# Layer-norm transitions of an eight-stage transformer kernel: statistics and most norms on ScalarE, first products in another order

## What was changed

In the six transitions that end in the common tail (to stages 1, 3, 4, 5, 6 and 7), the last addition of each batch also sums the new x along the features (accum_out). ScalarE squares 512 times the deviation from the mean and sums that, batch by batch, in place of the DVE's two batch-norm instructions. The DVE makes the inverse root from these sums and one more small operation, the shift. Six of the eight norms go to ScalarE as x times scale plus shift; batches 4 and 6 stay on the DVE. ScalarE's deviations, norms and high parts are interleaved in one fixed order. The first product of a stage (low-rank, q, or the gelu stage's first) does its eight matmuls with the high part of x first, waiting for the high parts of its half alone, and its four with the low part after a wait for these. In the gelu stage the product of the first half now stands before the turns of the second half.

```diff
+        def pe_project_fresh(pe, n, w, slot, half, last=True):
+            done = 8 * ln_no(n) + BH * (half + 1)
+            act_half = lambda part, c: xnT[:, part, c, half * HALF:(half + 1) * HALF]
+            pe.wait_ge(ln_high, done)
+            for part in range(2):
+                for c in range(DC):
+                    pe.matmul(proj[half][:, :], w[:, slot, part, c * P:(c + 1) * P], act_half(0, c),
+                              start=part == 0 and c == 0, stop=False)
+            pe.wait_ge(ln_low, done)
+            for c in range(DC):
+                mm = pe.matmul(proj[half][:, :], w[:, slot, 0, c * P:(c + 1) * P], act_half(1, c), start=False,
+                               stop=last and c == DC - 1)
+            return mm
...
         def dve_ln_rstd(dve, n, half):
...
+            if n in BN_STAGES:
+                dve.tensor_scalar(nw_v[:, cols], moments[:, cols, 1], EPS, None, ALU.add).then_inc(ln_rstd, 1)
+            else:
+                dve.tensor_scalar(nw_v[:, cols], sqdev[:, cols], 1.0 / D ** 3, EPS, ALU.mult, ALU.add).then_inc(ln_rstd, 1)
             dve.wait_ge(ln_rstd, 2 * n + half + 1)
             dve_rsqrt(dve, rstd[:, cols], nw_v[:, cols], nw_t[:, cols], ln_shifted, ln_newton, ln_calls[0])
             ln_calls[0] += 1
+            if n not in BN_STAGES:
+                dve.scalar_tensor_tensor(recentre[:, cols], sumx[:, cols], -1.0 / D, rstd[:, cols], ALU.mult, ALU.mult)\
+                   .then_inc(ln_rms, 1)
...
+        NORMED_DVE = (4, 6)
+        NORMED_ACT = (0, 1, 2, 3, 5, 7)
...
+        def dve_add_sum(dve, b, bank):
+            return dve.scalar_tensor_tensor(x[:, b, :], bank, 1.0, x[:, b, :], ALU.mult, ALU.add, accum_out=sumx[:, b:b + 1])
+
+        def act_ln_deviations(act, n, b):
+            act.wait_ge(ln_moments, 8 * n + b - 1)
+            unused = (sq[:, 0:2 * D].rearrange("p (i d) -> p i d", i=2) if n == 6 else ptbuf)[:, b % 2, :]
+            act.activation(unused, x[:, b, :], ACT.Square, scale=-float(D), bias=sumx[:, b:b + 1],
+                           accum_out=sqdev[:, b:b + 1]).then_inc(ln_moments, 1)
...
+        def act_ln_norm(act, n, b):
+            act.wait_ge(ln_rms, centred(n, b // BH))
+            if b >= BH:
+                act.wait_ge(ln_full, 8 * ln_no(n) + b - 3)
+            act.activation(normed[b % 4], x[:, b, :], ACT.Identity, scale=rstd[:, b:b + 1], bias=recentre[:, b:b + 1])\
+               .then_inc(ln_act_normed, 1)
...
-            pe.wait_ge(ln_low, 8 * ln_no(A.stage) + BH * (half + 1))
-            pe_project(pe, w_kv, 1, xnT, half).then_inc(A.events["pfull", half], 1)
+            pe_project_fresh(pe, A.stage, w_kv, 1, half).then_inc(A.events["pfull", half], 1)
...
+        def first_gelu_product(pe, half):
+            if half == 0:
+                F3.events.wait(pe, "split", F3.tile(0, 0, 0) + 1)
+            pe_project_fresh(pe, F3.stage, w_in, 0, half).then_inc(F3.events["pfull", half], 1)
...
         def pe_tail(pe, n, out_of):
...
+            if F3.stage == n:
+                first_gelu_product(pe, 0)
...
-        def act_tail(act, n):
+        def act_tail(act, n, wait_added):
...
-            for b in range(BH):
-                act_ln_high(act, n, b)
-            for what in "kv":
-                first_take(act, True, n, what)
+            for b in range(BH + 1):
+                deviations(b)
+            act_ln_norm(act, n, 0)
+            act_ln_norm(act, n, 1)
+            act_ln_high(act, n, 0)
+            deviations(5)
+            act_ln_high(act, n, 1)
+            act_ln_norm(act, n, 2)
+            deviations(6)
+            act_ln_norm(act, n, 3)
+            act_ln_high(act, n, 2)
+            deviations(7)
+            act_ln_high(act, n, 3)
+            first_take(act, True, n, "k")
             for F in (F0, F1):
                 if F.stage == n:
                     take_low_rank(act, F, 0)
+            act_ln_norm(act, n, 5)
+            act_ln_norm(act, n, 7)
+            first_take(act, True, n, "v")
             for b in range(BH, B):
                 act_ln_high(act, n, b)
...
         def dve_tail(dve, n, add_of):
...
+            for b in range(BH + 1):
                 add_of(b)
...
+            dve_ln_rstd(dve, n, 0)
+            add_of(5)
+            add_of(6)
+            dve_ln_low(dve, n, 0)
+            add_of(7)
+            for b in range(1, BH):
                 dve_ln_low(dve, n, b)
             dve_ln_rstd(dve, n, 1)
+            dve_ln_norm(dve, n, 4)
+            dve_ln_norm(dve, n, 6)
+            first_take(dve, False, n, "k")
+            first_take(dve, False, n, "v")
+            for b in range(4, B):
+                dve_ln_low(dve, n, b)
```

More of the change, by code:

```diff
@@ L298, in build @@
         rstd = sb("rstd", [P, B])
+        sumx = sb("sumx", [P, B])
+        sqdev = sb("sqdev", [P, B])
+        recentre = sb("recentre", [P, B])
         rrms = sb("rrms", [P, B])
@@ L433, in ln_no @@
             return LN_STAGES.index(n)
+        BN_STAGES = [0, 2]
         def dve_ln_stats(dve, n, b):
             dve.bn_stats(stats[:, b, :], x[:, b, :]).then_inc(ln_stats, 1)
-            dve.wait_ge(ln_stats, 8 * n + b + 1)
+            dve.wait_ge(ln_stats, 8 * BN_STAGES.index(n) + b + 1)
             dve.bn_aggr(moments[:, b, :], stats[:, b, :]).then_inc(ln_moments, 1)
@@ L444, in dve_ln_rstd @@
             dve.wait_ge(ln_moments, 8 * n + half * BH + BH)
-            dve.tensor_scalar(nw_v[:, cols], moments[:, cols, 1], EPS, None, ALU.add).then_inc(ln_rstd, 1)
+            if n in BN_STAGES:
+                dve.tensor_scalar(nw_v[:, cols], moments[:, cols, 1], EPS, None, ALU.add).then_inc(ln_rstd, 1)
+            else:
+                dve.tensor_scalar(nw_v[:, cols], sqdev[:, cols], 1.0 / D ** 3, EPS, ALU.mult, ALU.add).then_inc(ln_rstd, 1)
             dve.wait_ge(ln_rstd, 2 * n + half + 1)
@@ L448, in dve_ln_rstd @@
             ln_calls[0] += 1
-        def dve_ln_norm(dve, n, b):
[L451 to L456, removed]
+            if n not in BN_STAGES:
+                dve.scalar_tensor_tensor(recentre[:, cols], sumx[:, cols], -1.0 / D, rstd[:, cols], ALU.mult, ALU.mult)\
+                   .then_inc(ln_rms, 1)
@@ new lines, in centred, with dve_count, act_count @@
+        def centred(n, half):
+            return 7 + 2 * (ln_no(n) - 1) + half + 1
+        NORMED_DVE = (4, 6)
+        NORMED_ACT = (0, 1, 2, 3, 5, 7)
+        def dve_count(n, b):
+            return 8 + 2 * (ln_no(n) - 1) + NORMED_DVE.index(b) + 1
+        def act_count(n, b):
+            return 4 + 6 * (ln_no(n) - 1) + NORMED_ACT.index(b) + 1
+        def dve_add_sum(dve, b, bank):
+            return dve.scalar_tensor_tensor(x[:, b, :], bank, 1.0, x[:, b, :], ALU.mult, ALU.add, accum_out=sumx[:, b:b + 1])
@@ new lines, in act_ln_deviations @@
+        def act_ln_deviations(act, n, b):
[3 more added lines that the diff above has]
+                           accum_out=sqdev[:, b:b + 1]).then_inc(ln_moments, 1)
+        def dve_ln_norm(dve, n, b):
+            dve.wait_ge(ln_full, 8 * ln_no(n) + b - 3)
+            dve.wait_ge(ln_rms, centred(n, 1))
+            dve.tensor_scalar(normed[b % 4], x[:, b, :], rstd[:, b:b + 1], recentre[:, b:b + 1], ALU.mult, ALU.add)\
+               .then_inc(ln_normed, 1)
@@ L458, in pe_ln_turn @@
+        def act_ln_norm(act, n, b):
[4 more added lines that the diff above has]
+               .then_inc(ln_act_normed, 1)
         def pe_ln_turn(pe, n, b):
             m = ln_no(n)
-            pe.wait_ge(ln_normed, 8 * m + b + 1)
+            if b in NORMED_DVE:
+                pe.wait_ge(ln_normed, dve_count(n, b))
+            else:
+                pe.wait_ge(ln_act_normed, act_count(n, b))
@@ L530, in first_take, with deviations @@
                     take_projection(engine, on_act, A, 0, 0, what)
-        def act_tail(act, n):
+        def act_tail(act, n, wait_added):
             if n not in LN_STAGES:
                 return
-            for b in range(BH):
-                act_ln_high(act, n, b)
-            for what in "kv":
-                first_take(act, True, n, what)
+            def deviations(b):
+                wait_added(b)
+                act_ln_deviations(act, n, b)
+            for b in range(BH + 1):
[12 more added lines that the diff above has]
+            first_take(act, True, n, "k")
             for F in (F0, F1):
@@ L545, in dve_tail @@
         def dve_tail(dve, n, add_of):
-            turned = n in LN_STAGES
-            early = BH
-            for b in range(B):
+            for b in range(BH + 1):
                 add_of(b)
[L552 to L564, removed]
             if n > 7:
+                for b in range(BH + 1, B):
+                    add_of(b)
                 return
-            for b in range(2, BH if turned else 2):
+            dve_ln_rstd(dve, n, 0)
[4 more added lines that the diff above has]
+            for b in range(1, BH):
                 dve_ln_low(dve, n, b)
             dve_ln_rstd(dve, n, 1)
[L570 to L576, removed]
```

(35 more changed lines are left out.)

## What the kernel has to compute

```python
def _layernorm(x, axis=-1, eps=1e-05):
    m = jnp.mean(x, axis=axis, keepdims=True)
    v = jnp.var(x, axis=axis, keepdims=True)
    return (x - m) / jnp.sqrt(v + eps)
...
    x = x + _L0_xattn_ref(_layernorm(x, axis=-1), ctx_4096, ...)   # stage 0: 32 heads of 128
    x = x + _L0_ffn_ref(_layernorm(x, axis=-1), ...)               # stage 1: silu, low-rank additions
    x = x + _L1_xattn_ref(_layernorm(x, axis=-1), ctx_4096, ...)   # stage 2: small heads on patches
    x = x + _L1_ffn_ref(_layernorm(x, axis=-1), ...)               # stage 3: one of 32 rows picked per block
    x = x + _L2_xattn_ref(_layernorm(x, axis=-1), ctx_4096, ...)   # stage 4: 32 heads, 8 of keys, normed q and k
    x = x + _L2_ffn_ref(_layernorm(x, axis=-1), ...)               # stage 5: mixture of 8 low-rank experts
    x = x + _L3_xattn_ref(_layernorm(x, axis=-1), ctx_4096, ...)   # stage 6: 32 heads, 8 of keys, biases
    x = x + _L3_ffn_ref(_layernorm(x, axis=-1), ...)               # stage 7: gelu
    return x
```

## The kernel as it stood

| | before |
|---|---|
| median of 3 runs | 3104.26 us (3103.8 to 3109.13) |
| profiled execution: its own time, its span | 3107.48 us, 3105.7 us |
| TensorE matmul busy | 2946.2 us, 95% |
| DVE busy | 1775.8 us, 57% |
| ScalarE busy | 1046.8 us, 34% |
| GpSimd busy | 984.4 us, 32% |
| chain that ended last | PE 83%, DVE 10%, ACT 3%, issue 2% |

### Profiler output for the unedited kernel

How to read it: one execution, slowest core, us unless ns; L and a number is a source line. 1 busy time by engine, 2 the same in 40 slices (tenths; PEclk the granted TensorE clock), 3 DMA queues, 4 the chain that set the end, 5 groups by cost and what they waited for, 6 DMA issues and landing times.

```text
span 3105.7 us, 47797 instructions
## 1 busy us (share of the span) xinstructions
PE 2946.2 (95%) x16224; PEld 2496.9 (80%) x16224; DVE 1775.8 (57%) x3586; ACT 1046.8 (34%) x3482; POOL 984.4 (32%) x836
## 2 busy tenths in 40 slices
PE   7999999999989989899989999999899999999899
PEld 6888888888868857678778888888678888888687
DVE  6544444454552268878856666666764445444744
ACT  4222222222222237522144444444313333333332
POOL 4333333333222246433332223322213333332121
PEclk9999999999999989899999999999999999999999
DMA  3111111111111010011110011100011111110111
GB/s 119 41 47 40 46 33 49 32 40 46 36 48 48 26 42 29 26 35 34 39 35 28 28 34 34 34 29 22 25 41 38 41 37 34 34 34 21 44 45 47
DMA packets 68564, 119.73 MB, mean 39 GB/s; under 512 B 8682, under 2 KB 14186, under 8 KB 68066
## 3 DMA queue, kind: packets, MB, share of 16 engines
q1 hardware_dynamic: 68450, 118.26, 12.6%
HBM read 116.06 MB, written 2.10 MB: 38 GB/s over the span
## 4 chain that ended last, share of the span: by engine, by line
PE 83%; DVE 10%; ACT 3%; issue 2%; POOL 0%; DMA 0%; DVEq 0%; SPq 0%; ACTq 0%; POOLq 0%
PE proj L387 39%; PE outp L387 22%; PE heado L875 6%; PE score L842 4%; PE turn L862 3%; PE score L387 2%; DVE stats L437 1%; PE outp L1766 1%; PE score L1351 1%; DVE x L1140 1%; DVE xnT L480 1%; ACT sq L970 1%; ACT tbuf L982 1%; PE heado L1766 1%; ACT acts L1003 1%
## 5 line engine op out<-in xcount | busy, mean ns | idle before, releaser
L387 PE MATMUL outp<-w_out,acts 128*128 128x512 f32 x3288 | 842.3, 401 | 21.0 <-DVE x L1140 12.5
L387 PE MATMUL proj<-xnT,w_in 128*128 128x512 f32 x3288 | 787.3, 395 | 6.7 <-DVE xnT L480 2.6
L387 PEld LDWEIGHTS proj<-xnT,w_in 128*128 128x128 f32 x3288 | 616.3, 190 | 138.3 <-issue 4.1
L387 PEld LDWEIGHTS outp<-w_out,acts 128*128 128x128 f32 x3288 | 597.1, 189 | 148.5 <-DVE x L1140 17.9
L387 PE MATMUL proj<-ctxT,w_kv 128*128 128x512 f32 x1536 | 370.3, 397 | 25.0 <-POOL w_kv L623 18.3
L1140 DVE TENSOR_TENSOR x<-x,outp 128x512 f32<-128x512 f32 x384 | 261.0, 685 | 190.0 <-PE outp L387 187.9
L621 POOL TENSOR_TENSOR w_out<-ring,consts 128x512 fp32r<-128x512 f32 x96 | 102.0, 1062 | 840.3 <-PE outp L387 840.3
L387 PEld LDWEIGHTS proj<-ctxT,w_kv 128*128 128x128 f32 x1536 | 286.5, 189 | 91.2 <-issue 20.5
L925 DVE COPY big<-proj 128x512 f32<-128x512 f32 x136 | 93.7, 689 | 354.9 <-PE proj L387 354.7
L621 POOL TENSOR_TENSOR w_kv<-ring,consts 128x512 fp32r<-128x512 f32 x93 | 96.9, 1042 | 469.7 <-DMA ring<-in_L_wk 446.6
L1164 DVE TENSOR_TENSOR acts<-heado,acts 128x512 fp32r<-128x512 f32 x192 | 132.8, 692 | 174.1 <-ACT acts L1003 174.1
(11 more groups left out here) (280 smaller groups left out, 4031.7 us busy)
## 6 DMA issues: line engine op xcount, KB each, us to landing
ring<-in_L_wq SPq DMA_DIRECT2D x96, 256.0 KB, 2.7
ring<-in_L_wo SPq DMA_DIRECT2D x96, 256.0 KB, 2.7
ring<-in_F_in SPq DMA_DIRECT2D x52, 256.0 KB, 2.6
ring<-in_L_wk SPq DMA_DIRECT2D x48, 256.0 KB, 2.7
ring<-in_L_wv SPq DMA_DIRECT2D x48, 256.0 KB, 3.3
ring<-in_F_out SPq DMA_DIRECT2D x41, 256.0 KB, 2.7
x<-in_x SPq DMA_DIRECT2D x2, 1024.0 KB, 8.1
big<-in_ctxT SPq DMA_DIRECT2D x4, 512.0 KB, 7.7
```

The lines of the kernel that those rows point to most:

```text
L387: mm = pe.matmul(bank_ap, w_ap(a, c), rhs(b, c), start=first and c == 0 and n == 0, stop=last and c == chunks - 1 and n == len(PASSES) - 1)
```

## Expected

TensorE, busy 95% of the span, bounds the kernel; the DVE limits the six transitions. Gains of 7 + 4 + 2.5 + 7 = 20.5 us, about 21 us, give 3083 us, range 3066 to 3097 us.

## Measured

Run time stayed within half a per cent, down by 0.23%.

| | before | after |
|---|---|---|
| median, 12 runs of each side by side | 3106.77 us (3103.8 to 3117.2) | 3099.51 us (3095.83 to 3104.5) |
| ratio | | 0.9977, 95% interval 0.9969 to 0.9984 |
| profiled execution: its own time, its span | 3107.48, 3105.7 us | 3098.03, 3096.2 us |
| TensorE matmul busy | 2946.2 us | 2936.9 us |
| DVE busy | 1775.8 us | 1727.3 us |

The kernel is 7.3 us faster, a third of the 21 us that were forecast, and lies 2.5 us above the upper end of the range.

What follows compares the result with a forecast made beforehand.

Steps and rivals of the forecast that it cites:

- That term of the sum: Transition to stage 6, behind the mixture: 2 us won, as one of the two transitions to attention.
- 2 us of gain to each transition into an attention: Two transitions to attention: 2 us won each; k and v products read the context and already cover the second half.
- ScalarE's queue as the danger: Six transitions: in-order queue delays high parts 2 us more than the DVE did in each; then 3116 us; slower: chance 0.03.
- The transition to stage 4: 2 us forecast: Transition to an attention: 2 us won; its k and v products read the context and already cover the second half.
- The forecast's own order of ScalarE's work: Transition at 882 us: deviation passes and norms in order, four high parts between, the fourth ending near 900.7 us.
- The transition to stage 3: 3.5 us forecast: Transition to a stage with a low-rank product: about 3.5 us won, in each of two such transitions.
- 1.3 forecast: Transition at 882 us, to stage 1: the inverse root starts about 1.3 us sooner than 891.97.
- 2.6 forecast: Transition to stage 1: first product needs only high parts; the fourth ends near 900.7, against a start at 903.33: 2.6 us won.
- 3.5 forecast: Transition to stage 1, which has a low-rank product: about 3.5 us won, the second half's further 1 us included.
- that to the mixture: Transition to the mixture, stage 5: 2.5 us won.
- that to the last stage: Transition to stage 7: 7 us won; half of the first product fills a gap with TensorE busy 3.68 of 7.00 us.
- The price of a squaring pass: ScalarE in the transitions: a deviation pass should cost about 0.7 + 0.23 = 0.9 us.

## Looking back

### Why the prediction was wrong

- **The main cause.** 21 us were forecast, all from the six transitions, and 7.3 us came (3099.51 against 3106.77 us). The change as such is worth about 2 us, not clear of zero: with its three new tiles put where they move nothing, the kernel took 3106.69 us against 3108.66 (ratio 0.9994, 0.9985 to 1.0003). In the traces the transitions to stages 1, 5 and 7 gained some 12 us, but the one to stage 6, behind the mixture, for which the sum had 2 us of gain, lost 10.2 us. That term of the sum is the step that failed worst.

- **Where the gain went: ScalarE's program order.** The sum gave 2 us of gain to each transition into an attention. It took for granted that ScalarE squares each batch as soon as it is added. Behind the mixture eight copies of 0.28 us stand ahead of the squares in its program, and the last copy waits until TensorE is at its second to last batch. So the DVE was done with the additions ahead of the inverse root at 2277.66 us, but the first square began at 2283.66; the DVE waited 9.02 us, TensorE 5.83 us, and the product behind ran at a granted clock of 0.58 and took 4.76 in place of 2.99 us. There was nothing to win there either: before the change the first turns behind the mixture followed without a wait. With the squares of five batches put between those copies, the wait fell to 0.21 us, the product took 2.99 us, and this stretch lost 2.3 in place of 10.2 us. Timed on one chip, that kernel took 3094.14 us against 3098.88 (ratios 0.9954 and 0.9969, with intervals that just overlap). The prediction had named ScalarE's queue as the danger, but only for the high parts and as a delay spread over all six transitions. Summed over all transitions, TensorE waited 29.7 us for norms after the change and 26.4 us before: that wait was moved from the DVE to ScalarE, not removed.

- **The remaining 2.3 us there.** 1.6 us of it arise where the products of that tail start again, before any square. In the changed kernel the first of them runs more slowly (4.61 us for 12 matmuls, before 3.03), at a granted clock of 0.62 where it had been 1.00, behind an equal wait (2.69 and 2.68 us). No run isolated why the clock differs.

- **A gain nobody forecast: where a buffer lies.** The new tiles move the second weight buffer of the first attention from byte 220128 to 220224. Key products that read it fell from 5.86 to 5.75 us and value runs from 11.63 to 11.37 us, while a key product that reads the other buffer stayed at 5.73. The kernel before with the three tiles declared and unused gained 5.3 us in that stage, the changed kernel 6.8 and 5.2 us, and the changed kernel with the tiles behind everything else 0.7 us. In time the unused tiles gave 3104.23 against 3108.66 us (ratio 0.9993, 0.9984 to 1.0002), which is not clear of zero by itself. By the traces, about 5 of the measured 7.3 us are thus a side effect of declaring the tiles, and luck: the forecast gave nothing to that stage.

- **The transition to stage 4: 2 us forecast, 0.1 and 1.3 us lost in two traces.** Executions differ there by as much (one of the unchanged instructions stands at 2.0 us of loss), so no gain is shown, and a small one is not excluded. The k product there needs no high part; it waits for the fourth turn, and so for the fourth norm. The forecast's own order of ScalarE's work put that norm no earlier than before, and the 2 us were added all the same. TensorE's timelines of the kernel before and of the changed one show it:

```profile
1542.71 1.04 PE L465 MATMUL score<-consts,pbuf 128*128 128x128 f32 x8
```

```profile
1530.32 0.66 PE L527 MATMUL score<-consts,pbuf 128*128 128x128 f32 x4 [0.47 <-ACT pbuf L514]
1531.73 0.66 PE L527 MATMUL score<-consts,pbuf 128*128 128x128 f32 x4 [0.75 <-ACT pbuf L514]
1532.14 11.17 PE L390 MATMUL proj<-ctxT,w_kv 128*128 128x512 f32 x48
```

  Before, the third and fourth turn ran as one stretch of 1.04 us without a wait; now each waits for its norm on ScalarE, which has a high part and a square between the two.

- **The transition to stage 3: 3.5 us forecast, 0.4 and 2.1 in two traces.** Three more traces gained 0.3 to 0.6 us. The inverse root starts earlier, but runs there while GpSimd splits weights. The timeline of the changed kernel, DVE and then GpSimd:

```profile
1294.96 1.11 DVE L432 TENSOR_TENSOR nw_t<-rstd,nw_v 128x4 f32<-128x4 f32 x1
1296.11 1.18 DVE L434 SCALAR_TENSOR_TENSOR nw_t<-nw_t,rstd 128x4 f32<-128x4 f32 x1
1297.32 1.19 DVE L436 SCALAR_TENSOR_TENSOR rstd<-nw_t,rstd 128x4 f32<-128x4 f32 x1
```

```profile
1294.78 1.27 POOL L1349 TENSOR_TENSOR w_kv<-brow,w_kv 128x512 fp32r<-128x512 f32 x1
1296.01 1.26 POOL L1338 TENSOR_TENSOR w_in<-ring,w_in 128x512 fp32r<-128x512 f32 x1
1297.23 1.26 POOL L1338 TENSOR_TENSOR w_out<-ring,w_out 128x512 fp32r<-128x512 f32 x1
```

  Operations of four columns that take 0.16 us elsewhere take 1.11 to 1.19 us, each ending with the GpSimd operation beside it. Before the change three operations were held so (1.11, 1.18 and 1.18 us), after it a fourth as well (0.96 us). The Trainium skill, "SBUF — State Buffer", section "Who interferes with whom", says that a DVE instruction with two SBUF inputs contends with a GpSimd instruction that reads SBUF; the trace agrees for the three shown. The fourth, an integer shift, reads one tile only, so that sentence does not cover it. The inverse root as a whole took 6.24 us (1293.48 to 1299.72) where it had taken 5.43 us (1306.17 to 1311.60). That is 0.8 us of the 3.1 us that are missing in this trace; the rest stays open. No run took GpSimd's work away, so this share is read from the trace alone.

- **What was right.** In the transition to stage 1, counted from TensorE's own progress at 884 us, the inverse root started 1.3 us sooner (0.5 to 1.8 over five traces; 1.3 forecast) and the first product 2.8 us sooner (2.0 to 3.3; 2.6 forecast). The transition gained 2.2 to 4.9 us in five traces (3.5 forecast), that to the mixture 2.0 to 2.6 us (2.5), that to the last stage 3.6 to 5.0 us (7). An execution of the unchanged instructions stands at 1.0 us of gain in the first of these and at 2.3 in the last, so these sizes are good to some 2 us. That the first product waits for the high parts alone is worth 7 to 10 us in the whole kernel: with a wait for the low parts put ahead of it, the kernel took 3108.89 us against 3108.66, and the moved weight buffer was still in it. So the rest of the change, taken together, cost time, the 10 us behind the mixture above all. In the last stage that wait took away only 0.7 us; the gain there goes with the place of the first product, which fills the gap ahead of the second half's turns, but no run put the product back. The price of a squaring pass was too high: 0.9 us forecast, 0.70 us from one to the next.

### What to carry to other kernels

Before work is moved to an idle engine, read what stands ahead of it in that engine's program at each place where it will run: the idle share says nothing of an in-order queue whose next instruction waits for another engine. When a stage that a change does not touch becomes faster, compare durations of equal instructions and the addresses of their buffers before crediting the change; declaring the new buffers in the old kernel, unused, tells the two apart. And sum a transition by the instruction that TensorE needs next, a norm here and a high part there, not by one figure for all of them.

### What the runs showed of the hardware

- TensorE's matmuls depend on where the weight buffer starts: at byte 220128 of a partition a value run took 11.63 us and a key product 5.86 us, at byte 220224 11.37 and 5.75 us, in every trace with one or the other placing. Only these two places were run, so whether the multiple is what matters, and which, is open; 220224 is a multiple of 64 and 220128 of 32 only.
- With about 1 us more of waiting in front of it (2.17 us in place of 1.09 to 1.11), the second half's product of the transitions to stages 1 and 3 ran at a granted clock of 0.58 and 0.57 in place of 1.00; in the first of them the twelve matmuls took 4.8 in place of 3.2 us. The wait alone does not decide it: the first half's product in the transition to stage 1 ran at 1.00 behind a wait of 1.83 us in one trace (8 matmuls in 2.08 us) and at 0.56 behind 1.10 us in another (3.44 us).
- A norm on ScalarE with scale and bias from tiles lasted 0.81 us for 512 columns, a square with its bias from a tile 0.72 us, and a copy 0.60 us. In a row they follow each other more closely, norms and squares every 0.70 us and copies every 0.48 to 0.49 us. The read of a sum lasts 0.19 us on ScalarE and 0.08 us on the DVE, but overlaps the operation before it: the squares' 0.70 us include it.
